# Decoder layer with mixture of experts: the expert stage written out tile by tile instead of looped

### What does this kernel compute?

```python
topk_idx, w = _route(xf, router_w, e_bias)
fe = topk_idx.reshape(-1)
order = jnp.argsort(fe, stable=True)
tok = order // K
sorted_x = xf[tok]
group_sizes = jnp.bincount(fe, length=E).astype(jnp.int32)
g = jax.lax.ragged_dot(sorted_x, gate_w, group_sizes)
u = jax.lax.ragged_dot(sorted_x, up_w, group_sizes)
h = jax.nn.silu(g) * u
o = jax.lax.ragged_dot(h, down_w, group_sizes)
o = o * w.reshape(-1)[order][:, None]
routed = jnp.zeros_like(xf).at[tok].add(o)
return (shared + routed).reshape(Bq, Tq, Cq)
```

### What was edited?

On ScalarE, TensorE and VectorE the loops over turns of eight tiles are replaced by Python loops over all 320 tiles, so that tile numbers, semaphore counts and buffer numbers are constants; GpSimd keeps its loop. TensorE's expert numbers come into registers four at a time, one such load every four tiles, instead of one load for each tile, and no registers are carried from turn to turn. ScalarE already loaded its row numbers four at a time; it now does so at multiples of four, and two such loads instead of three precede its first row load. To align the loads of four, `r_eid` and `r_row` change their places in the arena. VectorE's last eviction no longer waits for the scatter of eight tiles before, for which its index step of the same tile has already waited. The routing weights' three small VectorE steps (`e_equal`, `e_weighted`, `e_gathered`) come every third tile instead of at steps 1, 3 and 5 of a turn.

```diff
-        r_eid = ar.take(EID, parts=1).bitcast(I32)
-        r_row = ar.take((1 - ar.at) % 4 + EID, parts=1).bitcast(I32)[:, -EID:]
+        r_eid = ar.take(-ar.at % 4 + EID, parts=1).bitcast(I32)[:, -EID:]
+        r_row = ar.take(EID, parts=1).bitcast(I32)
...
+            firsts = []
+            for t in range(0, EB, 4):
+                firsts += e_places(t)
+            for t in range(EB):
+                e_load(t, firsts[t])
+            firsts = firsts[EB:]
+            for t in range(-AHEAD, SLOT_TILES):
+                if in_range(t + AHEAD, SLOT_TILES):
+                    if (t + AHEAD) % 4 == 0 and t + AHEAD + EB < SLOT_TILES:
+                        firsts = e_places(t + AHEAD + EB)
+                    e_turn(t + AHEAD, firsts[(t + AHEAD) % 4] if t + AHEAD + EB < SLOT_TILES else None)
+                if in_range(t + 2, SLOT_TILES):
+                    e_gate(t + 2)
...
-            def expert(it, t):
-
-                return pe.value_load(r_eid[0:1, bass.ds(it * EB + t, 1)], min_val=0, max_val=EXPERTS - 1)
+            def e_experts(t):
+
+                _, eid = nc.values_load_multi_w_load_instructions(
+                    r_eid[0:1, t:t + 4], engines=(PE_ENGINE,), min_val=0, max_val=EXPERTS - 1)
+                return list(eid)
...
-            def e_steps(it, eid):
...
-                for b in range(EB):
-                    if real(b + 3):
-                        e_turn(it, b + 3)
-                    if real(b + 2):
-                        e_gate_up(it, b + 2, eid[b + 2])
-                    if real(b + 3):
-                        eid.append(expert(it, b + 3))
-                    if real(b + 1):
-                        e_turn_hidden(it, b + 1)
-                    e_down(it, b, eid[b])
-                return eid[EB:]
...
-            hold(e_steps(0, eid))
-            with pe.Fori(1, LAST) as it:
-                hold(e_steps(it, in_hand()))
-            e_steps(LAST, in_hand())
+            eid = e_experts(0) + e_experts(4)
+            for t in range(-AHEAD, SLOT_TILES):
+                if in_range(t + 3, SLOT_TILES):
+                    e_turn(t + 3)
+                if in_range(t + 2, SLOT_TILES):
+                    e_gate_up(t + 2)
+                if t > 0 and t % 4 == 0 and t + 4 < SLOT_TILES:
+                    eid[(t + 4) % EB:(t + 4) % EB + 4] = e_experts(t + 4)
+                if in_range(t + 1, SLOT_TILES):
+                    e_turn_hidden(t + 1)
+                if t >= 0:
+                    e_down(t)
...
-            def e_out(it, t):
-                dve.wait_ge(e_dn_ok, it * EB + t + 1)
-                wait_from_one(dve, e_st[t % EB], (it + t // EB) * 16)
+            def e_out(t):
+                dve.wait_ge(e_dn_ok, t + 1)
                 nc.vector.tensor_copy(e_o[t % EB], psum[:, 6 + t % 2, 0:D]).then_inc(e_o_ok, 1)
...
-            e_steps(0)
-            e_steps(1, 0)
-            with dve.Fori(2, TILES + 1) as it:
-                e_steps(it, it - 1)
-            with dve.Fori(TILES + 1, LAST) as it:
-                e_steps(it)
-            e_steps(LAST)
-            e_out(LAST, EB - 1)
+            for t in range(-AHEAD, SLOT_TILES + 1):
+                for part, at in ((e_index, t + 3), (e_out, t - 1), (e_hidden, t + 2), (e_turned, t + 1)):
+                    if in_range(at, SLOT_TILES):
+                        part(at)
+                n = t - EB
+                if n >= 0 and n % 3 == 0 and n // 9 < TILES:
+                    (e_equal, e_weighted, e_gathered)[n // 3 % 3](n // 9)
```

More of the change, by code:

```diff
@@ L50 @@
 ACT_ENGINE = mybir.EngineType.Activation
+PE_ENGINE = mybir.EngineType.PE
+AHEAD = 3
 EPS = 1e-5
@@ L874, in _, with e_places @@
             act.wait_ge(r_eid_ld, 2 * 16)
-            def e_places(it, t, count):
+            def e_places(t):
                 _, first = nc.values_load_multi_w_load_instructions(
-                    r_row[0:1, bass.ds(it * EB + t, count)], engines=(ACT_ENGINE,), min_val=0, max_val=SLOTS - P,
+                    r_row[0:1, t:t + 4], engines=(ACT_ENGINE,), min_val=0, max_val=SLOTS - P,
                     skip_runtime_bounds_check_because="r_tables keeps every entry between zero and SLOTS - P")
@@ L884, in e_load, with e_turn @@
                 act.dma_start(e_xs[t % EB], d_rows[bass.ds(first, P), :]).then_inc(e_ld[t % EB], 16)
-            firsts = e_places(0, 0, 4) + e_places(0, 4, 4) + e_places(0, EB, 3)
-            for b in range(EB):
-                e_load(b, firsts[b])
-            def e_turn(it, t, first):
-                act.wait_ge(e_tp_ok, it * EB + t + 1)
+            def e_turn(t, first):
+                act.wait_ge(e_tp_ok, t + 1)
                 nc.scalar.copy(flat(e_xT[t % 2]), psum[:, t % 2, 0:D]).then_inc(e_xT_ok, 1)
-                if in_range(it * EB + t + EB, SLOT_TILES):
-                    act.wait_ge(e_ix_ok, it * EB + t + 1)
+                if first is not None:
+                    act.wait_ge(e_ix_ok, t + 1)
@@ L896, in e_turn, with e_gate @@
                     e_load(t + EB, first)
-            def e_gate(it, t):
-                act.wait_ge(e_gu_ok, it * EB + t + 1)
+            def e_gate(t):
+                act.wait_ge(e_gu_ok, t + 1)
                 nc.scalar.activation(e_sg[t % 2], psum[:, 2 + t % 2, 0:HID], ACT.Silu).then_inc(e_sg_ok, 1)
[L902 to L917, removed]
+            firsts = []
[11 more added lines that the diff above has]
+                    e_gate(t + 2)
@@ L1288, in _, with e_turn @@
             pe.wait_ge(d_res_ok, CHUNKS)
-            def expert(it, t):
-                return pe.value_load(r_eid[0:1, bass.ds(it * EB + t, 1)], min_val=0, max_val=EXPERTS - 1)
-            def e_turn(it, t):
-                pe.wait_ge(e_ld[t % EB], (it + t // EB) * 16 + 16)
+            def e_experts(t):
+                _, eid = nc.values_load_multi_w_load_instructions(
+                    r_eid[0:1, t:t + 4], engines=(PE_ENGINE,), min_val=0, max_val=EXPERTS - 1)
+                return list(eid)
+            def e_turn(t):
+                pe.wait_ge(e_ld[t % EB], t // EB * 16 + 16)
                 for k in range(KD):
@@ L1298, in e_turn, with e_gate_up @@
                 ins.then_inc(e_tp_ok, 1)
-            def e_gate_up(it, t, eid):
-                pe.wait_ge(ld_ring, eid * 16 + 16)
-                pe.wait_ge(e_xT_ok, it * EB + t + 1)
+            def e_gate_up(t):
+                pe.wait_ge(ld_ring, eid[t % EB] * 16 + 16)
+                pe.wait_ge(e_xT_ok, t + 1)
                 for k in range(KD):
-                    ins = mm(psum[:, 2 + t % 2, 0:2 * HID], e_xT[t % 2][:, k, :], r_ring[:, eid % RING, k * D:(k + 1) * D],
+                    ins = mm(psum[:, 2 + t % 2, 0:2 * HID], e_xT[t % 2][:, k, :], r_ring[:, eid[t % EB] % RING, k * D:(k + 1) * D],
@@ L1305, in e_gate_up, with e_turn_hidden @@
                              start=(k == 0), stop=(k == KD - 1))
                 ins.then_inc(e_gu_ok, 1)
-            def e_turn_hidden(it, t):
-                pe.wait_ge(e_h_ok, it * EB + t + 1)
+            def e_turn_hidden(t):
+                pe.wait_ge(e_h_ok, t + 1)
                 turn(psum[:, 4 + t % 2, 0:P], e_h[t % 2], s_ident[:, :]).then_inc(e_ht_ok, 1)
[L1312 to L1316, removed]
-                   stop=True).then_inc(e_dn_ok, 1)
@@ L1319, in e_steps @@
-            def e_steps(it, eid):
-                def real(t):
-                    return in_range(it * EB + t, SLOT_TILES)
-                for b in range(EB):
-                    if real(b + 3):
-                        e_turn(it, b + 3)
-                    if real(b + 2):
-                        e_gate_up(it, b + 2, eid[b + 2])
-                    if real(b + 3):
-                        eid.append(expert(it, b + 3))
-                    if real(b + 1):
-                        e_turn_hidden(it, b + 1)
-                    e_down(it, b, eid[b])
-                return eid[EB:]
@@ L1337, in _ @@
[L1337 to L1351, removed]
@@ L1353, in _, with e_down @@
-            hold(e_steps(0, eid))
-            with pe.Fori(1, LAST) as it:
-                hold(e_steps(it, in_hand()))
-            e_steps(LAST, in_hand())
+            def e_down(t):
+                wait_from_one(pe, e_o_ok, t - 1)
+                pe.wait_ge(e_hT_ok, t + 1)
+                mm(psum[:, 6 + t % 2, 0:D], e_hT[t % 2], r_ring[:, eid[t % EB] % RING, 2 * D:3 * D], start=True,
+                   stop=True).then_inc(e_dn_ok, 1)
+            eid = e_experts(0) + e_experts(4)
[10 more added lines that the diff above has]
+                    e_down(t)
@@ L1798, in _, with e_index, e_hidden, e_turned @@
             d_add(CHUNKS - 1)
-            def e_index(it, t):
-                dve.wait_ge(e_tp_ok, it * EB + t + 1)
-                wait_from_one(dve, e_st[t % EB], (it + t // EB) * 16)
+            def e_index(t):
+                dve.wait_ge(e_tp_ok, t + 1)
+                wait_from_one(dve, e_st[t % EB], t // EB * 16)
```

(13 more changed lines are left out.)

### What does the profiler show before the change?

One profiled execution on the slowest core, in us unless ns is written; L12 is line 12 of the kernel. 1 busy time (PEld: TensorE's weight loads), 2 busy tenths in 40 slices (PEclk: granted clock), 3 DMA queues, 4 the chain that ended last, 5 costly groups with the idle time before them and its releaser, 6 DMA issues.

```text
span 2292.3 us, 40975 instructions
## 1 busy us (share of the span) xinstructions
PE 1914.6 (84%) x9016; PEld 1282.5 (56%) x9017; DVE 1694.3 (74%) x3756; ACT 1179.0 (51%) x2134; POOL 1223.6 (53%) x905
## 2 busy tenths in 40 slices
PE   6993789898998988998989879985999998999700
PEld 2331446555555655666877645554777766777500
DVE  5796999999998999975698866212666655665488
ACT  3676677686776867764666642322333332333200
POOL 0000888786877879751136765664555554555400
PEclk9996899999999999999998879997999998999855
DMA  4244322312132121319942252224676667555487
GB/s 137 118 168 189 106 78 68 97 47 97 43 100 84 57 98 47 97 54 330 339 160 80 93 166 76 95 97 145 184 213 172 193 200 211 172 150 149 166 312 281
DMA packets 167590, 324.91 MB, mean 142 GB/s; under 512 B 21667, under 2 KB 112805, under 8 KB 156453
## 3 DMA queue, kind: packets, MB, share of 16 engines
q1 hardware_dynamic: 88260, 168.14, 22.8%
q10 hardware_dynamic: 51552, 78.65, 11.9%
q0 software_dynamic: 27648, 76.58, 9.1%
HBM read 173.61 MB, written 149.69 MB: 141 GB/s over the span
## 4 chain that ended last, share of the span: by engine, by line
PE 55%; DVE 20%; issue 9%; ACT 6%; DMA 5%; POOL 2%; ACTq 1%; DVEq 1%; SPq 0%; POOLq 0%
PE psum L1304 12%; DVE arena L1485 8%; PE psum L1316 7%; PE psum L1059 6%; PE psum L1026 5%; PE psum L1242 3%; PE psum L1297 3%; DMA arena<-d_outs 3%; PE psum L967 2%; DVE arena L1502 2%; PE psum L970 2%; ACT arena L726 2%; PE psum L1075 2%; PE psum L1310 2%; ACT psum L753 2%
## 5 line engine op out<-in xcount | busy, mean ns | idle before, releaser
L1485 DVE TENSOR_TENSOR_SCAN arena<-psum,arena 128x512 f32<-128x512 f32 x512 | 622.1, 1265 | 39.9 <-ACT psum L753 32.0
L598 POOL TENSOR_TENSOR arena<-arena 128x2048 f32<-128x2048 f32 x128 | 580.5, 4536 | 0.1
L636 POOL DMA_INDIRECT d_outs<-arena x320 | 307.0, 960 | 293.5 <-DVE arena L1818 194.8
L753 ACT ACTIVATE psum<-arena,a_neg 128x512 f32 (+1 forms) x512 | 350.4, 689 | 127.0 <-DVE arena L1485 123.4
L1026 PEld LDWEIGHTS psum<-s_ident,arena 128*128 128x128 f32 x2048 | 244.9, 145 | 304.2 <-ACT arena L726 115.1
L1059 PE MATMUL psum<-arena,s_ident 128*128 128x512 f32 x768 | 407.7, 614 | 0.0
L1026 PE MATMUL psum<-s_ident,arena 128*128 128x128 f32 x2048 | 314.6, 285 | 72.1 <-ACT arena L726 54.7
L1304 PE MATMUL psum<-arena 128*128 x1280 | 336.6, 386 | 13.3 <-DMA arena<-in_experts 11.4
L629 POOL DMA_INDIRECT d_rows<-arena,s_ct x256 | 248.2, 970 | 134.2 <-issue 82.5
L726 ACT ACTIVATE arena<-psum,s_ct 128x512 f32<-128x512 f32 x384 | 259.3, 676 | 53.4 <-PE psum L1026 40.7
L1809 DVE TENSOR_TENSOR arena<-arena,psum 128x128 f32<-128x128 f32 x320 | 92.1, 288 | 205.7 <-ACT arena L900 205.7
(11 more groups left out here) (210 smaller groups left out, 2801.0 us busy)
## 6 DMA issues: line engine op xcount, KB each, us to landing
d_rows<-arena SPq DMA_DIRECT2D x40, 1056.0 KB, 12.3
arena<-d_rows ACTq DMA_DIRECT2D x320, 132.0 KB, 2.3
arena<-d_bc SPq DMA_DIRECT2D x128, 256.0 KB, 3.2
arena<-d_outs ACTq DMA_DIRECT2D x32, 1024.0 KB, 7.2
arena<-in_experts SPq DMA_DIRECT2D x64, 384.0 KB
arena<-d_delta SPq DMA_DIRECT2D x9, 1024.0 KB, 4.8
arena<-d_xc SPq DMA_DIRECT2D x9, 1024.0 KB, 8.0
arena<-d_sz SPq DMA_DIRECT2D x9, 1024.0 KB, 7.1
```

The costliest lines, as they stand in the source:

```text
L598: nc.gpsimd.tensor_tensor(c_dbx[:, n % 2, :].rearrange("p (g t) -> p g t", g=DG), c_u[:, c % 2, :].rearrange("p (g t) -> p g t", g=DG), b, ...
L636: pool.indirect_dma_start(d_outs, bass.IndirectOffsetOnAxis(ap=e_idx[b], axis=0), e_o[b], None).then_inc(e_st[b], 16)
L753: nc.scalar.activation(psum[:, DA + g % DA_BANKS, :], c_delta[:, c % 2, g * CHUNK:(g + 1) * CHUNK], ACT.Exp, scale=a_neg[:, g, n:n + 1]).t ...
L1485: nc.vector.tensor_tensor_scan(c_h[:, n % HSLOTS, g, :], psum[:, DA + g % DA_BANKS, :], c_dbx[:, n % 2, g * CHUNK:(g + 1) * CHUNK], c_carr ...
```

### How fast was the old version?

| what | value |
|---|---|
| median of 3 executions | 2288.6 us (2288.36 to 2290.23) |
| profiled execution, its own time | 2294.24 us |
| its span | 2292.3 us |
| mean granted TensorE clock | 0.922 of full speed |
| PE busy | 1914.6 us (84%) |
| DVE busy | 1694.3 us (74%) |
| ACT busy | 1179.0 us (51%) |
| POOL busy | 1223.6 us (53%) |
| DMA | 324.91 MB, mean 142 GB/s |
| chain that ended last, by engine | PE 55%; DVE 20%; issue 9%; ACT 6%; DMA 5% |

### What was predicted before the run?

The prediction took TensorE's matmuls to bound the expert stage: 48 for loop turns, minus 2.5 around the weight wait, plus 1 for ScalarE's row load, minus 2 for code supply, gives 44.5 us gained: 2244 us, range 2236 to 2264 us.

### What happened to the run time?

The edit saved 0.54% of the run time.

The changed kernel takes 2275.5 us (median of 5, 2273.15 to 2279.28) against 2288.4 us (median of 5) for the kernel before: a ratio of 0.9946, 95% interval 0.9934 to 0.9957, so about 13 us faster (10 to 15). Forecast were 2244 us, in a range of 2236 to 2264 us, and a gain of 44.5 us; the measured time is 11.5 us above that range.

What follows compares the result with a forecast made beforehand.

Steps and rivals of the forecast that it cites:

- TensorE sets the pace: Expert stage: the chain of waits runs through TensorE's matmuls alone; straight-line tiles take 1.63 us each.
- A turn of eight tiles carries 1.27 us that is no array work: TensorE's expert loop: branch, register moves and wait values cost 1.27 us in each of 38 turns; removal gains 48 us.
- 2.5 around the wait for weights: Expert stage: around the 11.4 us wait for expert weights, serial weight loads set the pace; two turns gain nothing, minus 2.5 us.
- Expert numbers come with a quarter of the loads: TensorE in the expert stage: the change fetches expert numbers with a quarter of the loads; no separate size given.
- VectorE's and ScalarE's shorter streams are worth nothing: Expert stage: VectorE and ScalarE wait for TensorE, so shortening their instruction streams gains nothing.
- ScalarE's first row load goes out about 1 us earlier: ScalarE's first row load: it goes out one register load earlier, a gain of about 1 us.
- the strongest way to the other side: Expert stage: TensorE stands at new code while DMA is busy; ten 5.2 us stops give 2296 us; chance of slower 0.05.

### Why the prediction went the right way and missed the size

**Main cause.** The change took out the cost of the loop and put three quarters of it back, because it made TensorE's sequencer read and check four expert numbers in one piece. The written-out code with one expert number a tile takes 2250.7 us, 38 us less than the 2288.8 us of the looped kernel beside it; with four numbers read at once, as the change does, it takes 2275.5 us. The batch gives back about 25 us of 38 by the medians. In the traces the expert stage, from first to last gate/up matmul, is 585.1 us in the loop, 546.0 us written out with one number a tile, and 576.2 us written out with four at once: 39.1 us gained, 30.2 us returned, 0.39 us for each of the 78 batches in it.

**How the batch costs.** Reading four numbers is one load of 0.33 us and four bounds checks 0.27 us apart, 1.5 us in which TensorE's sequencer issues no array work. The gate/up block ahead of it takes 0.87 us, so the weights of the next two blocks come late: such a tile takes 1.8 to 2.5 us, with a median of 2.0, where the others take 1.63. Only in the worst of them, 25 times in all, does the array also stand on issue, for 0.3 us on average (8.0 us together); most of the 30 us is late weights and not an idle array. One load and one check, about 0.6 us, hide under the same block. With the loads of four kept and the four checks spread, one a tile, the kernel took 2247.5 us and the stage 545.6 us: the checks in one piece with the load cost the time, not the load of four by itself. With each load of four and its checks made twice it took 2411.6 us, and the array stood 1.44 us longer for each; the matmuls behind such a gap also ran at half clock in the stretch that was read. The Trainium skill, in "Runtime: NRT & Kernel Launch", section "Instruction fetch mechanics", puts a TENSOR_LOAD at about 200 ns a register even in bulk, from which an estimate would be 0.8 us for four. Here four registers from SBUF took 0.33 us and one 0.30 us, and the measurement decides.

Point by point:

- *TensorE sets the pace, at 1.63 us a tile in straight-line code.* Right: written out with one number a tile, the tiles follow each other at 1.62 to 1.64 us.
- *A turn of eight tiles carries 1.27 us that is no array work, 38 turns, 48 us less 2.5 around the wait for weights, all of it TensorE's.* Nearly right in size: the stage fell by 39.1 us with all three engines written out and one number a tile, where 45.5 were counted. It did not come from TensorE's part alone: with only that written out the stage fell by 31.5 us, to 553.6.
- *Expert numbers come with a quarter of the loads.* This is the step that failed. The count of the loads was taken for their cost, and no term was put in for the length of one piece. The load became rarer by four, but the four checks moved with it, and a piece of 1.5 us in one place costs what four pieces of about 0.6 us in four places do not. The missing term is the 30 us of the stage.
- *VectorE's and ScalarE's shorter streams are worth nothing.* The other engines' part was worth something, but not by shorter streams as far as the trace shows. With TensorE alone written out, one number a tile, the kernel took 2258.8 us, 8 us more than with all three. ScalarE, before it issues a row load, waits for the VectorE step that computes a tile's scatter indices; it did so 43 times in 250 us, instead of 9. Those waits went, and tiles followed each other at 1.63 us, as soon as VectorE had finished the routing weights' small steps, while both loops still ran; a turn took 13.5 us until then and 13.0 behind it. The change also moved those steps, from steps 1, 3 and 5 of a turn to every third tile, and the 8 us point to that. No run moved them alone. In the changed kernel itself, where TensorE still loses time at each batch, what that part is worth was not measured.
- *ScalarE's first row load goes out about 1 us earlier.* Right in direction: from the landing of the last sent rows to the first gate/up matmul it was 8.2 us before (1566.42 to 1574.63) and 6.1 us after (1557.95 to 1564.06), 2.1 us less, with one register load fewer and the others shorter.
- *TensorE may stand while long code comes in (the strongest way to the other side, 2296 us).* Did not happen. The instruction queues brought 2.23 MB instead of 1.53, and the variant with as much code (2.24 MB) and one number a tile shows tiles at 1.62 to 1.64 us. The same section of the Trainium skill says that the sequencer fetches the next page of code while it executes the current one, and that the cost of crossing into a new block is mostly hidden; these tile times agree.

### What carries over to other kernels?

On TensorE's sequencer the work counted here by its longest piece, not by its sum: pieces of 0.6 us in every tile hid under blocks of 0.87 us, and pieces of 1.5 us in every fourth did not. So compare the length of such a piece with the block of array work ahead of it; where between 0.6 and 1.5 us it begins to show was not measured. When loads of registers are batched, look at what comes with each value (here a bounds check of 0.27 us, against 0.33 us for the whole load) and spread that over the steps. When the engine that sets the pace becomes faster, look at what the next engines do in bursts: here 8 us of 38 hung on the other engines' part, and by the trace on where VectorE's small steps of 0.68 us stand, not on its loop.

### What did the runs show of the hardware?

A load of four registers from SBUF took 0.33 us on TensorE's sequencer and a load of one 0.30 us, while each bounds check took a step of 0.27 us; so with the checks four values cost 1.5 us and the load was the small part. Behind such a piece the two blocks that followed took 0.4 us more than in undisturbed tiles (0.32 + 0.61 us against 0.11 + 0.43), since their weights had not been loaded ahead, whether or not a gap on issue stood before them. These delays left the granted clock at 1.00. With the piece doubled, a gap of 1.44 us was followed by a stretch with a granted clock of 0.50, in which a gate/up block took 1.71 us instead of 0.87.
